# Node phases of a four-layer graph network: x and table written out apart, GpSimd copies the sums, activation tables fetched ahead of waits, x added at the end of a step

## The chip, the cores and the metric

The kernel runs on one core of a Trainium2 chip, as one program. The metric is device time in microseconds (us) of one execution, the median of repeated runs; lower is better. The engines are PE (TensorE), DVE (VectorE), ACT (ScalarE), POOL (GpSimd) and SP (SyncE, which here only issues DMAs and waits for them). Each runs its own list of instructions in order, and they meet through semaphores.

## The reference

12,500 nodes with 128 features pass through four residual graph layers over 212,500 edges. Each layer normalises the rows of x, applies a ReLU, gathers along the edges, sums per node, and adds to x:

```python
h = maximum(layernorm(x), 0); x = x + L0(h, edges, edge_attr_16, ...)   # attention, 4 heads, GELU, layernorm with scale and bias
h = maximum(layernorm(x), 0); x = x + L1(h, edges, edge_weight1, ...)   # weighted sum, GELU, matmul, bias, GELU
h = maximum(layernorm(x), 0); x = x + L2(h, edges, edge_attr_9, ...)    # tensor product, sum
h = maximum(layernorm(x), 0); x = x + L3(h, edges, ...)                 # mean, two matmuls, batch norm
```

## The kernel before, in words

Edge phases (`phase_attention`, `phase_sum`, `phase_tensor_product`) gather rows of a table in HBM and leave the sums per node in `sums`, transposed: features on partitions, 98 x 128 nodes along the free dimension. `aux` holds the denominators of the attention in layer 0.

Between two edge phases stands `phase_node`, three times (layer 0, 1, 2). This is the function that the change edits. It walks over the nodes in STEPS = 14 steps of BATCH = 7 blocks of 128 nodes, so a step's tile is 128 x 896. A step `it` does this:

- `gm` is a copy of 896 columns of `sums` (in layer 1 its GELU); in layer 0 `dens` is one of `aux` besides. ACT makes both.
- PE transposes `gm` into PSUM (`n_pT`), in layer 1 multiplies it by `w`; in layer 0 it transposes `dens` into `n_pden`. Event `nodes`.
- DVE makes `n_new` (layer 0) or `n_xc` (layer 1) of it: event `pre`. ACT applies the GELU in layers 0 and 1: event `act_`.
- In layer 0 DVE normalises `n_new`: statistics (L505, L509), `n_xc` (L1739), then `n_xout` (L1748), which also adds `n_xin`. In layers 1 and 2 the addition is one instruction (L1726). Event `xnew_`.
- `n_xout` is normalised: statistics, a square root on ACT (L525, `root_scalar`), a reciprocal and a bias (L517, L518), and a ReLU into `n_hout`. In layers 1 and 2 DVE makes `n_nrm` first (L1763). Events `ready`, `hnew`.
- In layer 2 PE transposes `n_hout` into `n_pH`, and ACT copies it to `aux` (`keep_turned`).
- SP waits for `hnew`, stores `n_xout` to the new x and `n_hout` to the next table (448 KB each), waits for both to land, and raises `kept`, on which DVE's addition and ACT's ReLU two steps later wait.
- POOL loads `n_xin` for the step two after the last `xnew_`; in layer 0 it then waits for the load and adds a row to it (L1594).

`in_pairs` gives every engine the same skewed loop: a turn handles the front of step `now` and the back of step `last`, the step before. ACT's table of functions must hold GELU or the square root when one is called; Relu and Copy work with either. A load of a table (ACT_TABLE_LOAD) is put in where the table changes, just ahead of the instruction that needs it.

Of the kernel before, what the change touches and what calls it, by code (L numbers as in the profile page):

```python
# [18 lines left out]
ACT = mybir.ActivationFunctionType  # L19
# [4 lines left out]
ds = bass.ds  # L24
# [1493 lines left out]
def phase_node(env, layer, xold, xnew, table, params):  # L1518
# [6 lines left out]
    with ExitStack() as ctx:  # L1525
# [21 lines left out]
            pH = ps("pH", [P, 1024])  # L1547
        counted = sem("counted")
        xl = [sem("xl0"), sem("xl1")]
        stored = [sem("stored0"), sem("stored1")]  # L1550
        loaded, chain, biased = sem("loaded"), sem("chain"), sem("biased")
        ev = {n: Event(sem(n)) for n in ("dens_", "gm_", "nodes", "pre", "act_", "xnew_", "ready", "hnew", "kept")}
        for n in ("varied", "rooted"):
            ev[n] = Event(sem(n), 2 if layer == 0 else 1)
        ev["rden_"] = Event(sem("rden_"), 2)
# [3 lines left out]
        with nc.Block() as block:  # L1559
            @block.sync  # L1560
            def _(sp):
                if layer == 0:
                    sp.dma_start(params["degrees"], aux[68:69, 0:NP]).then_inc(counted, 16)
                    sp.dma_start(row[:, 0, :], params["scale"].to_broadcast([P, D])).then_inc(loaded, 16)
                    sp.dma_start(row[:, 1, :], params["bias"].to_broadcast([P, D])).then_inc(loaded, 16)
                if layer == 1:
                    sp.dma_start(row[:, 0, :], params["b"].to_broadcast([P, D])).then_inc(loaded, 16)
                    sp.dma_start(w[:], params["W"]).then_inc(loaded, 16)
                ev["kept"].start(sp)
                with sp.Fori(0, STEPS // 2) as half:  # L1570
                    i = half * 2
                    for r in range(2):

                        ev["hnew"].wait(sp, i + r)
                        sp.dma_start(blocks_of(xnew, i + r), xout[:, r]).then_inc(stored[r], 16)
                        sp.dma_start(blocks_of(table, i + r), hout[:, r]).then_inc(stored[r], 16)
                        sp.wait_ge(stored[r], i * 16 + 32)
                        sp.sem_inc(ev["kept"].sem, 1)
                if layer == 0:
                    sp.wait_ge(counted, 16)  # L1580

            @block.gpsimd
            def _(pool):
                if layer == 0:
                    with pool.Fori(0, STEPS // 2) as half:
                        i = half * 2
                        for r in range(2):
                            ev["xnew_"].wait(pool, i + r - 2)
                            pool.nop(nofuse=True)
                            pool.dma_start(xin[:, r], blocks_of(xold, i + r)).then_inc(xl[r], 16)  # L1590
                            pool.wait_ge(xl[r], i * 8 + 16)
                            pool.wait_ge(loaded, 32)
                            pool.nop(nofuse=True)
                            nc.gpsimd.tensor_tensor(xin[:, r], xin[:, r], row[:, 1, :].unsqueeze(1).to_broadcast([P, BATCH, D]), ALU.add)\  # L1594
                                .then_inc(biased, 1)
                else:
                    load_blocks(nc, pool, ((xold, xin, xl),), ev["xnew_"])
# [37 lines left out]
            @block.scalar  # L1635
            def _(act):
                a = nc.scalar
                for n in ("rooted", "dens_", "gm_", "act_", "hnew", "hT_"):
                    ev[n].start(act)

                def keep_turned(it):
                    ev["hturned"].wait(act, it)
                    act.nop(nofuse=True)
                    a.activation(aux[:, ds(it * BC, BC)], pH[:, 0:BC], ACT.Copy).then_inc(ev["hT_"].sem, 1)

                def turn(now, last):
                    if now:

                        it, r = now
                        ev["nodes"].wait(act, it - 1)  # L1650
                        act.nop(nofuse=True)
                        a.activation(gm[:], sums[:, ds(it * BC, BC)], ACT.Gelu_apprx_tanh if layer == 1 else ACT.Copy)\  # L1652
                            .then_inc(ev["gm_"].sem, 1)
                        if layer == 0:
                            a.activation(dens[:], aux[0:68, ds(it * BC, BC)], ACT.Copy).then_inc(ev["dens_"].sem, 1)
                        if layer == 2 and not isinstance(it, int):
                            keep_turned(it - 2)
                    elif layer == 2:
                        keep_turned(STEPS - 2)
                    if last:  # L1660
                        lt, lr = last
                        root_scalar(nc, act, ev, lt, 1, mv[:, 0], s1 if layer == 0 else s, epsc)
                        if layer == 0:
                            root_scalar(nc, act, ev, lt, 2, mv[:, 1], s, epsc)
                    if now and layer < 2:

                        ev["pre"].wait(act, it)
                        ev["xnew_"].wait(act, it - 2)
                        if layer == 0:
                            a.activation(new[:, r], new[:, r], ACT.Gelu).then_inc(ev["act_"].sem, 1)  # L1670
                        else:
                            a.activation(new[:, r], xc[:], ACT.Gelu_apprx_tanh).then_inc(ev["act_"].sem, 1)
                    if last:
                        ev["ready"].wait(act, lt)
                        ev["kept"].wait(act, lt - 2)
                        if layer == 1:
                            a.activation(hout[:, lr, :, 0:32], nrm[:, :, 0:32], ACT.Relu)
                            a.activation(hout[:, lr, :, 32:D].rearrange("p b (i u) -> p b i u", i=3),
                                         nrm[:, :, 32:D].rearrange("p b (u i) -> p b i u", i=3), ACT.Relu)\
                                .then_inc(ev["hnew"].sem, 1)  # L1680
                        elif layer == 2:
                            a.activation(hout[:, lr], nrm[:], ACT.Relu).then_inc(ev["hnew"].sem, 1)
                        else:
                            norm_relu(nc, hout[:, lr], xout[:, lr], s).then_inc(ev["hnew"].sem, 1)

                in_pairs(nc, act, turn)
                if layer == 2:
                    keep_turned(STEPS - 1)

            @block.vector  # L1690
            def _(dve):
# [10 lines left out]
                def turn(now, last):  # L1702
# [18 lines left out]
                    def add(step, what):  # L1721

                        it, r = step
                        dve.wait_ge(xl[r], (it - r) * 8 + 16)
                        ev["kept"].wait(dve, it - 2)
                        v.tensor_tensor(xout[:, r], xin[:, r], what, ALU.add).then_inc(ev["xnew_"].sem, 1)  # L1726

                    def renew():
# [4 lines left out]
                    if last:  # L1733
                        it, r = last
                        c = Chain(dve, chain, it * links)
                        if layer == 0:
                            def centre():
                                for b in range(BATCH):
                                    ins = v.scalar_tensor_tensor(out=xc[:, b, :], in0=new[:, r, b, :], scalar=mv[:, 0, b, 0:1],  # L1739
                                                                 in1=row[:, 0, :], op0=ALU.subtract, op1=ALU.mult)  # L1740
                                c(ins)

                            ev["act_"].wait(dve, it)
                            c(norm_vector(nc, dve, c, ev, it, 1, new[:, r], stats, mv[:, 0], s1, take, centre))
                            dve.wait_ge(biased, it + 1)
                            ev["kept"].wait(dve, it - 2)
                            for b in range(BATCH):
                                ins = v.scalar_tensor_tensor(out=xout[:, r, b, :], in0=xc[:, b, :], scalar=s1[:, 8 + b:9 + b],  # L1748
                                                             in1=xin[:, r, b, :], op0=ALU.mult, op1=ALU.add)
                            ins.then_inc(ev["xnew_"].sem, 1)  # L1750
# [5 lines left out]
                        else:  # L1756
                            def both():
                                take()
                                renew()
                            c(norm_vector(nc, dve, c, ev, it, 1, xout[:, r], stats, mv[:, 0], s, both))  # L1760
                            ev["hnew"].wait(dve, it - 1)
                            for b in range(BATCH):
                                ins = v.tensor_scalar(nrm[:, b, :], xout[:, r, b, :], s[:, 8 + b:9 + b], s[:, 16 + b:17 + b],  # L1763
                                                      ALU.mult, ALU.add)
                            ins.then_inc(ev["ready"].sem, 1)
                        assert c.n == links, c.n
                    else:
                        take()
# [236 lines left out]
```

## Time and profile before

| | us |
|---|---|
| median of 3 runs (lowest, highest) | 9630.01 (9628.3, 9633.77) |
| the profiled execution's own time | 9637.17 |
| its span | 9635.5 |
| first and last start of the three node phases' x additions | 2650.0 to 2844.3; 4973.9 to 5126.6; 7271.8 to 7389.2 |
| busy over the span: PE, DVE, ACT, POOL | 5277.9, 5573.5, 2440.8, 6481.2 |

The busy times are means over phases with quite different limits. The change touches only the three stretches in the fourth row, about 200, 170 and 140 us long, so what counts is the length of one step in each, and what the engines wait for there.

### The profile page before, as it was taken

To read this page: it belongs to the slowest core of one execution; us is meant where nothing else is said; L and a number is where in the kernel's file an instruction comes from. 1 tells how busy PE (TensorE), PEld (TensorE's weight loads), DVE (VectorE), ACT (ScalarE), POOL (GpSimd) and SP (SyncE) were. 2 spreads that over 40 slices of the span, in tenths; PEclk is the share of its full clock that TensorE was granted. 3 is DMA by queue.
4 is the path that set the end of the run, shared out by engine and by line. 5 is a ranking of instruction groups with operands and counts; after the bars stand their busy time and mean duration, and the time that the engine had idled before them with its cause. 6 is when DMAs were issued, how large, how long until landed. Compare 5 with 4: busy or idle time off the path is not lost. (4 is left out here: it accounts for less than half of the span.)

```text
span 9635.5 us, 148504 instructions
## 1 busy us (share of the span) xinstructions
PE 5277.9 (55%) x37721; PEld 4676.9 (49%) x38033; DVE 5573.5 (58%) x18424; ACT 2440.8 (25%) x8016; POOL 6481.2 (67%) x6790
## 2 busy tenths in 40 slices
PE   6677777777713333333334777777773333333334
PEld 5555555556513333333334777777773333333333
DVE  6899999999862222222236888888884222222223
ACT  2466666666540000000013333333332000000001
POOL 2566666666527777777744777777772777777774
PEclk6899999999955555555557888888886555555556
DMA  5222222222132222222222222222223222222223
GB/s 195 57 49 49 48 49 49 49 49 49 43 86 53 53 53 53 53 53 53 53 71 78 59 60 59 59 60 59 59 59 97 53 53 53 53 53 53 53 53 104
DMA packets 485154, 587.47 MB, mean 61 GB/s; under 512 B 234979, under 2 KB 363559, under 8 KB 485069
## 3 DMA queue, kind: packets, MB, share of 16 engines
q0 software_dynamic: 227104, 500.09, 20.3%
q1 hardware_dynamic: 257742, 86.41, 3.6%
q14 instruction: 62, 0.51, 0.0%
q8 instruction: 22, 0.36, 0.0%
q10 hardware_dynamic: 224, 0.10, 0.0%
HBM read 520.64 MB, written 65.45 MB: 61 GB/s over the span
## 5 line engine op out<-in xcount | busy, mean ns | idle before, releaser
L471 POOL DMA_INDIRECT s_rows<-table,s_slots x3328 | 3162.0, 950 | 1095.6 <-issue 1003.9
L1329 PE MATMUL s_pagg<-s_hot,s_rows 128*128 128x128 f32 x6656 | 1546.7, 426 | 2693.5 <-DMA s_rows<-table,s_slots 2693.5
L1329 PEld LDWEIGHTS s_pagg<-s_hot,s_rows 128*128 128x128 f32 x6656 | 1440.2, 328 | 2800.0 <-issue 2800.0
L471 POOL DMA_INDIRECT a_rows<-table,a_slots x1664 | 1582.7, 951 | 783.4 <-issue 476.7
L471 POOL DMA_INDIRECT p_rows<-table,p_slots x1664 | 1582.3, 951 | 553.3 <-issue 506.9
L1498 PE MATMUL p_pagg<-p_hot,p_prod 128*128 128x128 f32 (+1 forms) x9984 | 1453.3, 318 | 545.6 <-issue 491.3
L1313 DVE TENSOR_TENSOR sums<-sums,s_pagg 128x128 f32 x416 | 120.1, 289 | 2799.3 <-PE s_pagg L1329 2799.3
L1498 PEld LDWEIGHTS p_pagg<-p_hot,p_prod 128*128 128x128 f32 (+1 forms) x9984 | 1418.5, 221 | 580.5 <-issue 580.5
L1098 DVE TENSOR_REDUCE a_tmax<-a_pz 128x4 f32<-128x512 f32 x1664 | 1132.5, 685 | 20.3 <-PE a_pz L908 9.1
L908 PE MATMUL a_pz<-a_partsT,a_pick 96*128 96x128 bf16 x6656 | 695.9, 230 | 168.4 <-DVE a_tmax L1098 114.3
L905 PE MATMUL a_pz<-a_ident,a_far 128*128 128x512 bf16 x1353 | 561.6, 415 | 217.4 <-DVE a_tmax L1098 123.9
L908 PEld LDWEIGHTS a_pz<-a_partsT,a_pick 96*128 96x128 bf16 x6656 | 554.5, 104 | 234.9 <-issue 56.0
L1406 ACT ACTIVATE p_prod<-p_rows,p_fac 128x128 f32<-128x128 f32 x1664 | 508.7, 388 | 598.9 <-DMA p_rows<-table,p_slots 598.9
L1881 ACT ACTIVATE sums<-l_py,l_par 128x896 f32 x14 | 14.1, 1008 | 2147.0 <-PE l_py L1856 2147.0
L1053 ACT ACTIVATE a_msg<-a_rows,a_msg 128x32 f32<-128x32 f32 x2496 | 551.6, 308 | 6.7
L1652 ACT ACT_TABLE_LOAD x1 | 1.3, 1283 | 2114.9 <-PEq L109 2114.9
L1436 DVE TENSOR_TENSOR p_odd<-p_rows,p_pfac 128x1024 f32<-128x1024 f32 x416 | 511.0, 1228 | 0.0
L1303 DVE TENSOR_SCALAR s_hot<-iotaf,s_rel,s_wts 128x128 f32<-128x128 f32 x1664 | 446.9, 367 | 26.9
L968 PE MATMUL a_pagg<-a_msg,a_hot 128*128 128x133 f32 x3328 | 438.9, 285 | 0.4 <-ACT a_hot L1029 0.4
L1436 DVE TENSOR_TENSOR p_even<-p_rows,p_pfac 128x1024 f32<-128x1024 f32 x208 | 254.0, 1221 | 283.9 <-DMA p_rows<-table,p_slots 283.9
L968 PEld LDWEIGHTS a_pagg<-a_msg,a_hot 128*128 128x128 f32 x3328 | 410.4, 196 | 0.6 <-issue 0.6
L905 PEld LDWEIGHTS a_pz<-a_ident,a_far 128*128 128x128 bf16 x1664 | 166.9, 100 | 420.3 <-DVE a_tmax L1098 244.3
(260 smaller groups left out, 7614.1 us busy)
## 6 DMA issues: line engine op xcount, KB each, us to landing
s_rows<-table,s_slots POOLq DMA_INDIRECT x3328
a_rows<-table,a_slots POOLq DMA_INDIRECT x1664
p_rows<-table,p_slots POOLq DMA_INDIRECT x1664
x<-n_xout SPq DMA_DIRECT2D x42, 448.0 KB
table<-n_hout SPq DMA_DIRECT2D x42, 448.0 KB
t_eft<-in_ef POOLq DMA_DIRECT2D x14, 960.0 KB
shx<-t_fac SPq DMA_DIRECT2D x14, 960.0 KB, 5.6
p_fac<-shx SPq DMA_DIRECT2D x208, 64.0 KB
```

The lines of the kernel that those rows point to most:

```text
L471: g.indirect_dma_start(rows[:, r, t, 0:width], None, table, bass.IndirectOffsetOnAxis(slots[:, r * G + t:r * G + t + 1], 0)).then_inc(land ...
L905: pe.matmul(pz[:, t % 3, :], far[:, r, t, :], ident4[:].rearrange("p h e -> p (h e)"), start=True, stop=False)
L908: ins = pe.matmul(pz[:, t % 3, h * P:(h + 1) * P], pick[:, t * H + h, :], partsT[:, r % 2], start=False, stop=(h == H - 1))
L968: ins = pe.matmul(pagg[:, 0:DW + 1], hot[:, t, :], msg[:, q, t, :], start=(t == 0), stop=(t == G - 1))
L1053: ins = a.activation(msg[:, q, t, h * HD:(h + 1) * HD], rows[:, r, t, h * HD:(h + 1) * HD], ACT.Copy, scale=msg[:, q, t, D + h:D + h + 1])
L1098: v_.tensor_reduce(tmax[:, :, t], pz[:, t % 3, :].rearrange("p (h e) -> p h e", h=H), AX, ALU.max)\
L1303: ins = v_.tensor_scalar(hot[:, q, t, :], iotaf[:], rel[:, q, t:t + 1], wts[:, ds(tile + t, 1)], ALU.is_equal, ALU.mult)
L1313: v_.tensor_tensor(sums[:, ds(node, P)], sums[:, ds(node, P)], pagg[:, q, 0:P], ALU.add).then_inc(ev["added"].sem, 1)
L1329: ins = pe.matmul(pagg[:, q, 0:P], rows[:, r, t, :], hot[:, q, t, :], start=(t == 0), stop=(t == G - 1))
L1406: ins = a.activation(prod[:, q, t, 0:D], rows[:, r, t, :], ACT.Copy, scale=fac[:, r, t, 0:1])
L1436: return v_.tensor_tensor(into[:], rows[:, r, :, 32 + 32 * i1:64 + 32 * i1].unsqueeze(2).to_broadcast([P, G, 4, 32]), pfac[:, q, 0:G, 4 + ...
L1498: ins = pe.matmul(pagg[0:w, q, b * P:(b + 1) * P], prod[:, q, t, o:o + w], hot[:, q, t, :], start=(t == 0), stop=(t == G - 1))
```

## The change

1. SP runs in the skewed order: it stores `n_xout` as soon as `xnew_` says so and the table of the step before after it, with two events (`xkept`, `tkept`) in place of `kept`.
2. In layers 0 and 2 POOL, not ACT, copies `gm` (and `dens`), between its DMA for `n_xin` and the rest.
3. On ACT one-column activations of `epsc` stand ahead of waits, so that the table is loaded before the wait; in layer 0 the second root moves behind the GELU.
4. In layer 1 DVE's x addition moves behind `n_nrm`.

```diff
+                def turn(now, last):
+                    if now:
+                        it, r = now
+                        ev["xnew_"].wait(sp, it)
+                        sp.dma_start(blocks_of(xnew, it), xout[:, r]).then_inc(xstored[r], 16)
+                    if last:
+                        lt, lr = last
+                        ev["hnew"].wait(sp, lt)
+                        sp.dma_start(blocks_of(table, lt), hout[:, lr]).then_inc(tstored[lr], 16)
+                    if now:
+                        sp.wait_ge(xstored[r], (it - r) * 8 + 16)
+                        sp.sem_inc(ev["xkept"].sem, 1)
+                    if last:
+                        sp.wait_ge(tstored[lr], (lt - lr) * 8 + 16)
+                        sp.sem_inc(ev["tkept"].sem, 1)
...
+                def copy_sums(it):
+                    ev["nodes"].wait(pool, it - 1)
+                    pool.nop(nofuse=True)
+                    nc.gpsimd.tensor_copy(gm[:], sums[:, ds(it * BC, BC)]).then_inc(ev["gm_"].sem, 1)
+                    if layer == 0:
+                        nc.gpsimd.tensor_copy(dens[:], aux[0:68, ds(it * BC, BC)]).then_inc(ev["dens_"].sem, 1)
...
                     if last:
                         lt, lr = last
+                        if layer == 1:
+                            a.activation(s[:, 41:42], epsc[:], ACT.Sqrt)
                         root_scalar(nc, act, ev, lt, 1, mv[:, 0], s1 if layer == 0 else s, epsc)
-                        if layer == 0:
-                            root_scalar(nc, act, ev, lt, 2, mv[:, 1], s, epsc)
                     if now and layer < 2:
-
+                        a.activation(s[:, 40:41], epsc[:], ACT.Gelu if layer == 0 else ACT.Gelu_apprx_tanh)
                         ev["pre"].wait(act, it)
...
                     if last:
+                        if layer == 0:
+                            a.activation(s[:, 41:42], epsc[:], ACT.Sqrt)
+                            root_scalar(nc, act, ev, lt, 2, mv[:, 1], s, epsc)
                         ev["ready"].wait(act, lt)
-                        ev["kept"].wait(act, lt - 2)
+                        ev["tkept"].wait(act, lt - 2)
...
                             def both():
                                 take()
-                                renew()
+                                if layer == 2:
+                                    renew()
...
                             ins.then_inc(ev["ready"].sem, 1)
+                            if layer == 1:
+                                renew()
```

ACT in the loop of layer 0, one turn, before (L525 is the square root, L1670 the GELU, L531 the ReLU):

```order
L1652 ACTIVATE n_gm<-sums 128x896
L1655 REGISTER_ALU
L1655 ACTIVATE n_dens<-aux 68x896
L113 ISA
L525 ACT_TABLE_LOAD
L525 ACTIVATE n_s<-n_mv,epsc 128x7
L113 REGISTER_ALU
L525 ACTIVATE n_s<-n_mv,epsc 128x7
L113 REGISTER_ALU
L1670 ACT_TABLE_LOAD
L1670 ACTIVATE n_new<-n_new 128x896
L531 ACTIVATE n_hout<-n_xout,n_s 128x128 x7
```

The same turn in the changed kernel (L1696 and L1705 are the one-column activations, L1700 the GELU):

```order
L525 ACTIVATE n_s<-n_mv,epsc 128x7
L1696 ACT_TABLE_LOAD
L1696 ACTIVATE n_s<-epsc 128x1
L113 REGISTER_ALU
L1700 ACTIVATE n_new<-n_new 128x896
L1705 ACT_TABLE_LOAD
L1705 ACTIVATE n_s<-epsc 128x1
L113 REGISTER_ALU
L525 ACTIVATE n_s<-n_mv,epsc 128x7
L531 ACTIVATE n_hout<-n_xout,n_s 128x128 x7
```

The two copies are gone, there are still two table loads a turn, each with a one-column activation behind it that waits for nothing, and the second root stands behind the GELU.

POOL in the loop of layer 0 in the changed kernel, one step (before, the two COPY rows were not there, and all else stood in this order):

```order
L1619 DMA n_xin<-in_x 128x7x128
L113 REGISTER_ALU
L1598 ISA
L1598 COPY n_gm<-sums 128x896
L1600 REGISTER_ALU
L1600 COPY n_dens<-aux 68x896
L1624 TENSOR_TENSOR n_xin<-n_xin,n_row 128x896
```

DVE in the loop of layer 1, one turn, as a piece of the difference:

```order
-L1719 TENSOR_TENSOR n_xc<-n_pT,n_row 128x896
-L1726 TENSOR_TENSOR n_xout<-n_xin,n_new 128x896
-L517 RECIPROCAL n_s<-n_s 128x7
-L125 REGISTER_ALU
-L518 SCALAR_TENSOR_TENSOR n_s<-n_mv,n_s 128x7
-L125 REGISTER_ALU
-L1763 TENSOR_SCALAR n_nrm<-n_xout,n_s 128x128 x7
+L1752 TENSOR_TENSOR n_xc<-n_pT,n_row 128x896
+L517 RECIPROCAL n_s<-n_s 128x7
+L125 REGISTER_ALU
+L518 SCALAR_TENSOR_TENSOR n_s<-n_mv,n_s 128x7
+L125 REGISTER_ALU
+L1797 TENSOR_SCALAR n_nrm<-n_xout,n_s 128x128 x7
+L1759 TENSOR_TENSOR n_xout<-n_xin,n_new 128x896
```

The addition into `n_xout`, which waits for ACT's GELU of the same step, stood between `n_xc` and the reciprocal and now stands last in the turn.

## Rows read from the trace of the kernel before

**Rows 1.** Waits in the steady stretches of layers 0, 1 and 2 (us in total, times, longest).

```profile
DVE n_rden L1710 <- PE n_pden L1622: 23.3, 12, 2.1
DVE n_stats L505 <- ACT n_new L1670: 23.1, 12, 1.9
...
DVE n_xc L1719 <- PE n_pT L1615: 47.7, 13, 6.2
DVE n_xout L1726 <- ACT n_new L1672: 22.5, 13, 2.6
...
DVE n_xout L1726 <- SPq L1578: 43.5, 11, 4.1
```

**Rows 2.** Timeline, layer 0, one step: start, length (us), engine, line.

```profile
2710.37 1.93 DVE L1748 SCALAR_TENSOR_TENSOR n_xout<-n_xc,n_s,n_xin 128x128 f32<-128x128 f32 x7
2713.01 0.93 POOL L1590 DMA_DIRECT2D n_xin<-in_x  x1 [8.40 <-DVE n_xout L1748]
2717.26 1.45 DVE L505 BATCH_NORM_STATS2 n_stats<-n_new 128x6 f32<-128x128 f32 x7 [1.93 <-ACT n_new L1670]
2717.59 2.07 POOL L1594 TENSOR_TENSOR n_xin<-n_xin,n_row 128x896 f32<-128x896 f32 x1 [3.65 <-DMA n_xin<-in_x]
2719.42 1.96 DVE L1739 SCALAR_TENSOR_TENSOR n_xc<-n_new,n_mv,n_row 128x128 f32<-128x128 f32 x7
2719.76 0.93 ACT L1652 ACTIVATE n_gm<-sums 128x896 f32 x1
...
2723.40 0.19 DVE L1710 TENSOR_SCALAR n_rden<-n_pden 128x28 f32<-128x28 f32 x1 [2.02 <-PE n_pden L1622]
2725.51 1.93 DVE L1748 SCALAR_TENSOR_TENSOR n_xout<-n_xc,n_s,n_xin 128x128 f32<-128x128 f32 x7
2730.11 1.28 ACT L1670 ACT_TABLE_LOAD   x1
```

**Rows 3.** Timeline, layer 0, an early step, `n_xc` and POOL's addition side by side.

```profile
2644.22 3.74 DVE L1739 SCALAR_TENSOR_TENSOR n_xc<-n_new,n_mv,n_row 128x128 f32<-128x128 f32 x7
2645.48 2.08 POOL L1594 TENSOR_TENSOR n_xin<-n_xin,n_row 128x896 f32<-128x896 f32 x1 [5.23 <-DMA n_xin<-in_x]
```

**Rows 4.** POOL's groups over the span: busy us, mean ns of one.

```profile
L287 POOL MEMSET sums<- 128x12672 f32 x1 | 11.5, 11533 | 0.0
```

**Rows 5.** Timeline, layer 1, two steps.

```profile
5024.28 0.94 ACT L1652 ACTIVATE n_gm<-sums 128x896 f32 x1
...
5035.47 0.93 ACT L1652 ACTIVATE n_gm<-sums 128x896 f32 x1
...
5039.92 1.09 DVE L1719 TENSOR_TENSOR n_xc<-n_pT,n_row 128x896 f32<-128x896 f32 x1 [3.73 <-PE n_pT L1615]
5041.11 1.28 ACT L1672 ACT_TABLE_LOAD   x1 [3.10 <-DVE n_xc L1719]
...
5043.58 1.09 DVE L1726 TENSOR_TENSOR n_xout<-n_xin,n_new 128x896 f32<-128x896 f32 x1 [2.57 <-ACT n_new L1672]
5047.08 0.39 ACT L1677 ACTIVATE n_hout<-n_nrm 128x224 f32<-128x224 f32 x1 [3.72 <-DVE n_nrm L1763]
...
5048.36 0.93 ACT L1652 ACTIVATE n_gm<-sums 128x896 f32 x1
```

**Rows 6.** Timeline, layer 2, one step, and the last addition, eight steps on.

```profile
7314.13 1.09 DVE L1726 TENSOR_TENSOR n_xout<-n_xin,n_pT 128x896 f32<-128x896 f32 x1 [3.92 <-SPq L1578]
...
7317.54 0.95 ACT L1682 ACTIVATE n_hout<-n_nrm 128x896 f32<-128x896 f32 x1 [5.06 <-DVE n_nrm L1763]
...
7318.64 1.73 PE L1630 MATMUL n_pH<-identf,n_hout 128*128 128x128 f32 x7 [5.95 <-ACT n_hout L1682]
...
7320.16 1.70 PE L1617 MATMUL n_pT<-identf,n_gm 128*128 128x128 f32 x7
...
7323.66 1.09 DVE L1726 TENSOR_TENSOR n_xout<-n_xin,n_pT 128x896 f32<-128x896 f32 x1 [4.11 <-SPq L1578]
...
7389.16 1.09 DVE L1726 TENSOR_TENSOR n_xout<-n_xin,n_pT 128x896 f32<-128x896 f32 x1 [3.95 <-SPq L1578]
```

More of the change, by code:

```diff
@@ L1549, in phase_node @@
         xl = [sem("xl0"), sem("xl1")]
-        stored = [sem("stored0"), sem("stored1")]
+        xstored = [sem("xstored0"), sem("xstored1")]
+        tstored = [sem("tstored0"), sem("tstored1")]
         loaded, chain, biased = sem("loaded"), sem("chain"), sem("biased")
-        ev = {n: Event(sem(n)) for n in ("dens_", "gm_", "nodes", "pre", "act_", "xnew_", "ready", "hnew", "kept")}
+        ev = {n: Event(sem(n)) for n in ("dens_", "gm_", "nodes", "pre", "act_", "xnew_", "ready", "hnew", "xkept", "tkept")}
         for n in ("varied", "rooted"):
@@ L1568, in _ @@
                     sp.dma_start(w[:], params["W"]).then_inc(loaded, 16)
[L1569 to L1578, printed above, removed]
+                ev["xkept"].start(sp)
+                ev["tkept"].start(sp)
+                def turn(now, last):
[13 more added lines that the diff above has]
+                        sp.sem_inc(ev["tkept"].sem, 1)
+                in_pairs(nc, sp, turn)
                 if layer == 0:
@@ L1583, in _ @@
             def _(pool):
-                if layer == 0:
+                def copy_sums(it):
[4 more added lines that the diff above has]
+                        nc.gpsimd.tensor_copy(dens[:], aux[0:68, ds(it * BC, BC)]).then_inc(ev["dens_"].sem, 1)
+                if layer != 1:
+                    ev["gm_"].start(pool)
+                    ev["dens_"].start(pool)
+                if layer == 2:
                     with pool.Fori(0, STEPS // 2) as half:
@@ L1590, in _ @@
                             pool.dma_start(xin[:, r], blocks_of(xold, i + r)).then_inc(xl[r], 16)
+                            copy_sums(i + r)
+                elif layer == 0:
+                    with pool.Fori(0, STEPS // 2) as half:
+                        i = half * 2
+                        for r in range(2):
+                            ev["xnew_"].wait(pool, i + r - 2)
+                            pool.nop(nofuse=True)
+                            pool.dma_start(xin[:, r], blocks_of(xold, i + r)).then_inc(xl[r], 16)
+                            copy_sums(i + r)
                             pool.wait_ge(xl[r], i * 8 + 16)
@@ L1637, in _ @@
                 a = nc.scalar
-                for n in ("rooted", "dens_", "gm_", "act_", "hnew", "hT_"):
+                for n in ("rooted", "act_", "hnew", "hT_"):
                     ev[n].start(act)
+                if layer == 1:
+                    ev["gm_"].start(act)
                 def keep_turned(it):
@@ L1649, in turn @@
                         it, r = now
[L1650 to L1655, printed above, removed]
+                        if layer == 1:
+                            ev["nodes"].wait(act, it - 1)
+                            act.nop(nofuse=True)
+                            a.activation(gm[:], sums[:, ds(it * BC, BC)], ACT.Gelu_apprx_tanh).then_inc(ev["gm_"].sem, 1)
                         if layer == 2 and not isinstance(it, int):
@@ L1661, in turn @@
                         lt, lr = last
+                        if layer == 1:
+                            a.activation(s[:, 41:42], epsc[:], ACT.Sqrt)
                         root_scalar(nc, act, ev, lt, 1, mv[:, 0], s1 if layer == 0 else s, epsc)
-                        if layer == 0:
-                            root_scalar(nc, act, ev, lt, 2, mv[:, 1], s, epsc)
                     if now and layer < 2:
+                        a.activation(s[:, 40:41], epsc[:], ACT.Gelu if layer == 0 else ACT.Gelu_apprx_tanh)
                         ev["pre"].wait(act, it)
@@ L1724, in add @@
                         dve.wait_ge(xl[r], (it - r) * 8 + 16)
-                        ev["kept"].wait(dve, it - 2)
+                        ev["xkept"].wait(dve, it - 2)
                         v.tensor_tensor(xout[:, r], xin[:, r], what, ALU.add).then_inc(ev["xnew_"].sem, 1)
@@ L1745, in turn @@
                             dve.wait_ge(biased, it + 1)
-                            ev["kept"].wait(dve, it - 2)
+                            ev["xkept"].wait(dve, it - 2)
                             for b in range(BATCH):
@@ L1758, in both @@
                                 take()
-                                renew()
+                                if layer == 2:
+                                    renew()
                             c(norm_vector(nc, dve, c, ev, it, 1, xout[:, r], stats, mv[:, 0], s, both))
@@ L1765, in turn @@
                             ins.then_inc(ev["ready"].sem, 1)
+                            if layer == 1:
+                                renew()
                         assert c.n == links, c.n
```

## The prediction, made before the changed kernel ran

> **What bounds the kernel now.** I read the page for the whole, then the waits of each node phase, then its timeline step by step. Most of the span is edge phases that the change does not touch; three node phases of 14 steps are left, and in each one chain of handovers sets the step.
>
> Layer 0: DVE is nearly always at work, and waits twice a step, for PE's transposes of `dens` (23.3 us in 12 steps) and for ACT's GELU (23.1 in 12) [rows 1]. The timeline [rows 2] says why. The step is 2725.51 - 2710.37 = 15.14 us. ACT copies `gm` only after the ReLU of the step before, so PE is late and DVE idles 2.02. The GELU's table load (2730.11, 1.28 us) stands behind the second root, so DVE idles 1.93.
>
> Layer 1: nothing is full. Two steps take 5048.36 - 5024.28 = 24.08 us, 12.04 on average [rows 5]. The ring is `gm` (ACT), 14 matmuls, `n_xc`, the GELU, the addition, reciprocal and bias and `n_nrm`, the ReLU, and the next `gm`. DVE waits 22.5 us for the GELU in 13 steps [rows 1], 2.57 in every second step, when the table load comes after the wait for `n_xc`, and about 1.0 in the others.
>
> Layer 2: the step is (7389.16 - 7314.13) / 8 = 9.38 us [rows 6], and the addition waits 43.5 us in 11 steps for SP [rows 1], 3.95 each: SP must see both stores land before it raises `kept`.
>
> **Layer 2 after.** x is stored right after the addition and alone decides `xkept`, so that wait goes. What is late next is PE: the transposes into `n_pT` stand behind those of `n_hout`. From the addition's start to the ReLU 3.41, to PE 1.10, to its second group 1.52, that group 1.70, and some 0.07 to the next addition: 7.8 [rows 6]. I take 7.9, as lengths vary a little. 11 steps x (9.38 - 7.9) = 16. POOL's copy of `gm` has from one `nodes` to PE's second group, 6.0 us of cover; it runs beside the addition. The last x store no longer shares the end of the phase with the table's, and the first steps lose ACT's late `gm`: 3 more, an estimate with ends 0 and 5. Together 19.
>
> **Layer 1 after.** The GELU and the addition leave the ring. `gm` to `n_xc` 4.45 (5035.47 to 5039.92); `n_xc` 1.01 up to the reciprocal, taken from its 1.09 length; addition's end to ReLU 2.49 (5043.58 + 1.01 to 5047.08); ReLU to `gm` 1.28 [rows 5]. That is 9.23; I use 9.2. Cover: the GELU (0.95) lies beside DVE's 2.4 us of reciprocal to `n_nrm`; the addition and the next statistics (1.09 + 1.45 + 0.6) end 3.2 after `n_nrm`, while `n_xc` comes some 5.9 after it, so DVE still waits over 2 us for PE. ACT's turn grows by two one-column activations (at most 0.3 each, the nearest being the seven-column root) but totals under 7.3 us of 9.2, both table loads being ahead of their waits. If that cover went, the addition's 1.1 us would come back. 12 steps x 2.84 = 34; the first step and the end of the phase, estimated, 2 (0 to 4). Together 36.
>
> **Layer 0 after.** Both of DVE's waits go: 15.14 - 2.02 - 1.93 = 11.19. ACT: the GELU starts right after `pre`, with its table in; the second root comes when statistics are ready, with its table in. ACT's seven ReLUs end before the next first root is missed. PE: `gm` and `dens` are copied right after POOL's DMA. Against the start of `n_xout`: DMA 2.64 to 3.57, two copies to about 5.4, transposes done at 6.5, needed at 9.1. What is new is POOL beside DVE. One copy's cost lies between POOL's memset, 11533/12672 = 0.91 ns an element, so 0.8 us [rows 4], and its two-input addition, 2.07 us [rows 2]; I take 0.9, nearer the memset, since a copy has one input. On this clock the two copies take 3.6 to 5.4, and L518 (two SBUF inputs) falls due at about 4.7. The addition on POOL falls at 7.2 (2717.59 - 2710.37) or up to a microsecond later, as its load now shares the DMA engines with two stores. DVE's `n_xc` moves up from 9.05 to 9.05 - 1.93 = 7.12, and lasts to 9.1. So they collide in every step, where before POOL's addition fell on the statistics. The price is in the trace: where they met, `n_xc` took 3.74 us against 1.96 [rows 2, 3], 1.8 more. The price of a copy on L518 is 0 to 0.7 us, and I take 0.4. Step 11.2 + 1.8 + 0.4 = 13.4; ends 11.2 (they miss each other) and 14.2 (copies as dear as the addition, 1.0 on L518). 12 x (15.14 - 13.4) = 21; the last turn, without its late GELU, and the earlier last store give 3, the first `gm` behind POOL's DMA takes 1. Together 23, between 10 and 50.
>
> The Trainium skill (SBUF — State Buffer, SBUF: two separate sides) says that a GpSimd operation that reads SBUF and a VectorE one with two SBUF inputs lock each other out for a whole instruction. By that rule, with which rows 3 agree (1.8 us lost beside a 2.08 us addition), the change's copies and its earlier `n_xc` pay; were the ports free, the sum would be that of a step of 11.2 us. The skill (GPSIMD Engine Reference, 4.1 Engine selection) holds one-input work on GpSimd to be roughly line rate, about 1.03 cycles at 1.2 GHz by its section 3, an estimate of 0.8 us for a copy; no row here shows one.
>
> **Sum.** 23 + 36 + 19 = 78 us. The profiled execution took 9637.2, so 9559; it stands 7.2 above the median, so 9552. The extra semaphore operations are issued by engines that wait anyway.
>
> **Rivals.**
>
> A, the collision misses. If `n_xin` lands over 2 us later than now because two stores are under way, POOL's addition starts after `n_xc` and meets work with at most one SBUF input. The step in layer 0 is 11.2 to 12.2, a further 12 x 1.2 to 2.2 = 14 to 26 us: about 9530. For it: three transfers of 448 KB are issued within a microsecond. Against it: a load alone needs 3.65 us after its issue [rows 2], and two more would have to cost it more than half as much again.
>
> B, the contention is dearer: slow copies, L518 and `n_xc` both blocked whole, and the load late enough to block the second part. Step 14.2 to 14.8; layer 0 gives 4 to 12: about 9567. For it: the rows of POOL's addition are the only POOL arithmetic here. Against: the memset [rows 4].
>
> C, the waits come back in layers 1 and 2. In layer 1 two stores and a load start within 1 us in each step; if they need more than 9 us, SP's next x store slips and `xkept` gates the addition again. Now two stores are seen landed 5.1 us after the ReLU's end (7318.49 to 7323.6) [rows 6], so this would need nearly double. It would leave some 25 to 35 us in all: about 9600, or no change that can be measured if layer 0 gains nothing either.
>
> D, slower. The copies on POOL set the step: in layer 0 the ring of DMA, two copies, `dens` transposes, L1710 to the end of `n_xout` is about 3.6 + 2C + 1.1 + 2.1 us for a copy of C, as it goes from one `n_xout` start to the next. That is 15.14 for C = 4.2. To eat what layers 1 and 2 give, 55 us over 12 steps, or 4.6 us a step, C has to be 6.5, three times POOL's two-input addition on the same tile. Then the kernel ends above 9630. Against it stand both rows.
>
> **How the numbers follow.** The case of the sum has 0.55 (its own range 9535 to 9570), A 0.2 (9515 to 9538), B 0.12 (9560 to 9582), C 0.1 (9585 to 9630, half of it within 0.2% of 9630), D 0.03 and more. Below 9520 and above 9585 no more than 0.2 is left: low 9520, high 9585. A measurement of this kernel can tell about 0.2%, 19 us, from no change. Faster by more: 0.55 + 0.2 + 0.12 + 0.05 = 0.92; same 0.05; slower 0.03.
>
> **What would show it.** In the changed profile: layer 0 steps of 13.4, no wait of L1743 for PE and none of the statistics for the GELU, one of the seven `n_xc` instructions about 2 us long in each step beside POOL's addition; COPY groups with a mean near 900 ns; layer 1 steps of 9.2 in both parities, every table load ahead of its wait, DVE's `n_xc` still waiting for PE; layer 2 steps of 7.9, its addition released by PE, not by SP. It is wrong if a copy costs several microseconds, if `n_xc` keeps its 1.96 us, or if SP shows up again as the releaser of an addition.

## The result, and the profile after

| | us |
|---|---|
| changed kernel, median of 4 (lowest, highest) | 9519.89 (9513.11, 9520.3) |
| kernel before, beside it, median of 4 | 9629.15 (9626.53, 9633.77) |
| ratio, 95% interval | 0.9884 (0.9867 to 0.9901) |
| the profiled execution, and its span | 9520.19, 9518.5 |

The change saves 109 us, 1.2%, where 78 were forecast, and the median lies just under the lower end of the range, 9520. Run again beside other kernels (below) it came to 9527.26 against 9625.92, 99 us less. The direction and the mechanisms of layers 1 and 2 held. In layer 0 a collision that was forecast for every step failed to come in eleven of twelve, and the phase gave 43.4 us where 23 were forecast.

To see where the time went I measured each node phase in both traces: in layer 0 from its first DMA to SP's load of `pairs` in the phase behind it, in layer 1 from the load of `n_w` to that of `p_w`, in layer 2 from POOL's first load of `n_xin` to the next load of `pairs`.

| us | before | changed | gain | forecast |
|---|---|---|---|---|
| layer 0 | 226.99 | 183.57 | 43.4 | 23 |
| layer 1 | 177.26 | 138.49 | 38.8 | 36 |
| layer 2 | 139.68 | 122.60 | 17.1 | 19 |
| sum | | | 99.3 | 78 |

The two profiled executions are 117.0 us apart. The other 17.7 fell in phases that the change does not touch, 10.2 of it ahead of the first node phase, which begins at 2631.00 in one trace and at 2620.82 in the other. Over the ten traces of this study that start lies between 2619.65 and 2638.80, and the two latest starts (2638.36 and 2638.80) belong to kernels that differ from the changed one only inside the node phases. I take it for variation and no effect of the change.

The waits in the steady stretches of layers 0, 1 and 2, to be held against [rows 1]:

```profile
DVE n_s L517 <- ACT n_s L525: 3.7, 10, 0.4
DVE n_stats L505 <- DVE n_xout L1781: 1.0, 5, 0.2
...
DVE n_xc L1752 <- PE n_pT L1645: 32.4, 12, 4.4
...
DVE n_xout L1759 <- PE n_pT L1647: 25.1, 10, 2.5
```

The first two rows are layer 0, the third is layer 1, the last is layer 2. In layer 0 DVE no longer waits for PE's `dens` transposes or for the GELU; all that is left is 0.37 us a step for the root, which it had before too, and 0.2 in every second step. In layer 1 it waits only for the matmuls, in layer 2 for PE and no longer for SP.

One step of layer 0 in the changed kernel, as in [rows 2] (start, length, engine, line):

```profile
2676.96 1.93 DVE L1781 SCALAR_TENSOR_TENSOR n_xout<-n_xc,n_s,n_xin 128x128 f32<-128x128 f32 x7
...
2679.07 0.38 SPq L1577 DMA_DIRECT2D x<-n_xout  x1
...
2679.55 0.51 SPq L1581 DMA_DIRECT2D table<-n_hout  x1
2679.61 0.93 POOL L1619 DMA_DIRECT2D n_xin<-in_x  x1 [2.79 <-DVE n_xout L1781]
2680.53 0.94 POOL L1598 COPY n_gm<-sums 128x896 f32 x1
...
2681.40 0.94 POOL L1600 COPY n_dens<-aux 68x896 f32 x1
...
2681.81 0.56 DVE L518 SCALAR_TENSOR_TENSOR n_s<-n_mv,n_s 128x7 f32<-128x7 f32 x1
...
2684.44 1.93 DVE L1772 SCALAR_TENSOR_TENSOR n_xc<-n_new,n_mv,n_row 128x128 f32<-128x128 f32 x7
...
2686.20 2.10 POOL L1624 TENSOR_TENSOR n_xin<-n_xin,n_row 128x896 f32<-128x896 f32 x1 [3.86 <-DMA n_xin<-in_x]
...
2688.51 0.62 DVE L1781 SCALAR_TENSOR_TENSOR n_xout<-n_xc,n_s,n_xin 128x128 f32<-128x128 f32 x2
```

The step is 2688.51 - 2676.96 = 11.55 us, forecast 13.4. The copies take 0.94 (forecast 0.9) and lie where they were placed, and L518, which meets one, takes 0.56 instead of 0.17: 0.4, as taken. But `n_xc` keeps its 1.93. POOL's addition starts 9.24 us after `n_xout`, when `n_xc`, from 7.48 to 9.41, is all but done. Two stores and the load are issued within 0.6 us, and the load lands 5.66 after its issue is through (2680.54 to 2686.20), where alone it took 3.65 [rows 2].

Only the first step of the loop is another. No table is ready to be stored there, so one store stands beside the load:

```profile
2639.84 1.93 DVE L1781 SCALAR_TENSOR_TENSOR n_xout<-n_xc,n_s,n_xin 128x128 f32<-128x128 f32 x7
...
2642.47 0.92 POOL L1619 DMA_DIRECT2D n_xin<-in_x  x1 [6.41 <-DVE n_xout L1781]
...
2647.65 3.74 DVE L1772 SCALAR_TENSOR_TENSOR n_xc<-n_new,n_mv,n_row 128x128 f32<-128x128 f32 x7
2648.01 2.18 POOL L1624 TENSOR_TENSOR n_xin<-n_xin,n_row 128x896 f32<-128x896 f32 x1 [2.81 <-DMA n_xin<-in_x]
```

The load lands 4.62 us after its issue (2643.39 to 2648.01), the addition starts 8.17 after `n_xout`, `n_xc` takes 3.74, and this step is 13.78 long. The eleven others are 11.55 to 11.79.

Layer 1, one step against [rows 5], and the two additions of layer 2 against [rows 6]:

```profile
4964.14 1.08 DVE L1759 TENSOR_TENSOR n_xout<-n_xin,n_new 128x896 f32<-128x896 f32 x1
...
4965.55 0.93 ACT L1685 ACTIVATE n_gm<-sums 128x896 f32 x1
...
4970.01 1.09 DVE L1752 TENSOR_TENSOR n_xc<-n_pT,n_row 128x896 f32<-128x896 f32 x1 [2.55 <-PE n_pT L1645]
...
4971.53 1.88 DVE L1797 TENSOR_SCALAR n_nrm<-n_xout,n_s 128x128 f32<-128x128 f32 x7
4973.33 1.08 DVE L1759 TENSOR_TENSOR n_xout<-n_xin,n_new 128x896 f32<-128x896 f32 x1
...
7196.58 1.09 DVE L1759 TENSOR_TENSOR n_xout<-n_xin,n_pT 128x896 f32<-128x896 f32 x1 [2.52 <-PE n_pT L1647]
...
7204.54 1.09 DVE L1759 TENSOR_TENSOR n_xout<-n_xin,n_pT 128x896 f32<-128x896 f32 x1 [2.54 <-PE n_pT L1647]
```

The steps are 9.19 (forecast 9.2) and 7.96 (forecast 7.9). In both the engine that ends DVE's wait is PE.

### The profile page after: what moved, and what is told of

It reads as the page before. It is cut to its first block and busy times, and to the rows that moved or that the text cites. A ratio compares the mean times of both kernels' runs of the same rounds, so it can differ in the third digit from the quotient of the medians.

```text
span 9518.5 us, 148648 instructions
## 1 busy us (share of the span) xinstructions
PE 5272.0 (55%) x37721; PEld 4671.3 (49%) x38033; DVE 5568.5 (59%) x18424; ACT 2411.9 (25%) x8030; POOL 6509.7 (68%) x6832
## 5 line engine op out<-in xcount | busy, mean ns | idle before, releaser
L1685 ACT ACT_TABLE_LOAD x1 | 1.3, 1283 | 2111.4 <-PEq L109 2111.4
```

## The experiments

Each kernel is the changed one with one edit, and each ratio is against the kernel before, run beside it (9624.7 for the first four, 9625.92 for the rest).

**Table store first.** This asks whether the two engines would collide if the load landed earlier.

```diff
-                    if now:
+                    if now and layer != 0:
                         (wait for xnew_, store x)
                     if last:
                         (wait for hnew, store the table)
+                    if now and layer == 0:
+                        (wait for xnew_, store x)
```

> The changed kernel, but in layer 0 SP issues the table store of the step before as soon as its rows are ready, some 6 us ahead of the x store, so that only one store is under way beside the load of n_xin. Theory 1: the addition on POOL costs 1.8 us whenever it falls on n_xc, and the changed kernel escapes this only because its load lands 2 us later behind two stores (addition at 9.2 us after the start of n_xout, n_xc from 7.5 to 9.4, step 11.6). Then here the addition starts at 7.2 to 8.5, one instruction of n_xc takes about 2.1 us, the layer 0 step is 13.0 to 13.5 and the whole is 17 to 22 us slower than the changed kernel. Theory 2: the two engines do not disturb each other in the loop (what was seen in an early step was something else). Then the step stays 11.6 and the time the same.

Measured: 9544.76 us, ratio 0.9918 (0.9901 to 0.9934); layer 0 phase 203.53 us, 20.0 more than the changed kernel. Layer 0's timeline:

```profile
2692.78 1.93 DVE L1787 SCALAR_TENSOR_TENSOR n_xout<-n_xc,n_s,n_xin 128x128 f32<-128x128 f32 x7
...
2695.41 0.93 POOL L1625 DMA_DIRECT2D n_xin<-in_x  x1 [5.98 <-DVE n_xout L1787]
...
2700.29 3.74 DVE L1778 SCALAR_TENSOR_TENSOR n_xc<-n_new,n_mv,n_row 128x128 f32<-128x128 f32 x7
2700.63 2.20 POOL L1630 TENSOR_TENSOR n_xin<-n_xin,n_row 128x896 f32<-128x896 f32 x1 [2.48 <-DMA n_xin<-in_x]
2701.05 0.37 SPq L1583 DMA_DIRECT2D table<-n_hout  x1
...
2706.26 0.88 DVE L1787 SCALAR_TENSOR_TENSOR n_xout<-n_xc,n_s,n_xin 128x128 f32<-128x128 f32 x3
```

With one store beside it the load lands 4.29 us after its issue (2696.34 to 2700.63), the addition starts 7.85 after `n_xout`, `n_xc` takes 3.74, and the step is 13.48. This is the collision that the prediction priced, 1.8 us, here in all twelve steps.

**The same without POOL's addition.** The bias row of layer 0's norm is left out of the result.

```diff
-                            nc.gpsimd.tensor_tensor(xin[:, r], xin[:, r], row[:, 1, :].unsqueeze(1).to_broadcast([P, BATCH, D]), ALU.add)\
-                                .then_inc(biased, 1)
+                            pool.sem_inc(biased, 1)
```

> As the table-first kernel, with the addition on POOL in layer 0 left out (the bias row is not added, all else is computed). Theory 1: with nothing on POOL to meet n_xc the step is 11.5 to 11.7 whenever the load lands, some 20 us less than table-first in all. Rival: the order of the stores itself slows the step (SP held up, or x kept too late for the addition on DVE); then the step stays where table-first has it, about 13.2.

Measured: 9522.5 us, ratio 0.9892 (0.9876 to 0.9909); layer 0 phase 180.33 us, 23.2 less than table-first.

```profile
2687.27 1.93 DVE L1786 SCALAR_TENSOR_TENSOR n_xout<-n_xc,n_s,n_xin 128x128 f32<-128x128 f32 x7
...
2694.79 1.93 DVE L1777 SCALAR_TENSOR_TENSOR n_xc<-n_new,n_mv,n_row 128x128 f32<-128x128 f32 x7
```

`n_xc` is back at 1.93, and the starts of `n_xout` are 11.68 and 11.56 apart. From the first `n_xout` to the thirteenth table-first takes 161.54 us and this kernel 139.74: 21.8 less, twelve times 1.8. The other 1.4 lie ahead of the first `n_xout`. So the order of the stores costs nothing by itself: the 20 us that table-first loses to the changed kernel are the meeting of the addition and `n_xc` in eleven more steps. Theory 2 and the rival fall.

The same rows show how little room the late load has on its other side. `n_xout` needs POOL's addition, which in the changed kernel ends 11.34 us after the start of `n_xout`, and the next `n_xout` starts at 11.55. In the one step in which it ended at 11.64 the step was 11.79, against 11.70 for the same step here, where there is no addition to wait for.

**Stores together, as before.** This takes only the split of the stores away.

```diff
-                in_pairs(nc, sp, turn)
+                (the loop before: wait for hnew, store x, store the table, wait for both, then raise xkept and tkept)
```

> The changed kernel with SP as before: x and table of a step stored together after the ReLU, both awaited. Layer 2: the addition waits for SP again, step 9.4 instead of 7.95, 16 us. Layer 1: step 9.15 as it is. Layer 0: the stores start about 6 us after n_xout and are through before the next load, so the load is alone and lands early; by theory 1 the addition meets n_xc and the step is 13.0 to 13.5, 17 to 22 us more; by theory 2 it stays 11.6. In all 36 to 42 us over the changed kernel by theory 1, 17 to 20 by theory 2.

Measured: 9573.17 us, ratio 0.9944 (0.9927 to 0.996), some 46 to 53 us more than the changed kernel's two medians. By phases: layer 0 202.15 (+18.6), layer 1 140.64 (+2.2), layer 2 139.60 (+17.0, the whole gain of that phase gone, with SP again the releaser), 38 in all. One step of its layer 0, and one addition of its layer 2:

```profile
2704.90 2.07 POOL L1617 TENSOR_TENSOR n_xin<-n_xin,n_row 128x896 f32<-128x896 f32 x1 [1.80 <-DMA n_xin<-in_x]
2705.20 3.50 DVE L1765 SCALAR_TENSOR_TENSOR n_xc<-n_new,n_mv,n_row 128x128 f32<-128x128 f32 x7
...
7247.34 1.09 DVE L1752 TENSOR_TENSOR n_xout<-n_xin,n_pT 128x896 f32<-128x896 f32 x1 [3.81 <-SPq L1581]
```

In layer 0 `n_xc` took 3.27 to 3.75 us. The split of the stores is thus worth as much in layer 0 as in layer 2. In layer 0, 16.7 of the 18.6 us lie between the first and the last `n_xout`, where the split pushes the load out of the way, and 2.0 behind the last one. The profiled execution is 58.6 us longer than the changed kernel's, and 18.0 of what goes beyond 38 lie ahead of the first node phase; for the executions behind the medians no trace shows where the 8 to 15 us beyond 38 lie.

**No one-column activations.** This asks whether it matters that the tables are loaded ahead of the waits.

```diff
                         if layer == 1:
-                            a.activation(s[:, 41:42], epsc[:], ACT.Sqrt)
...
-                        a.activation(s[:, 40:41], epsc[:], ACT.Gelu if layer == 0 else ACT.Gelu_apprx_tanh)
...
-                            a.activation(s[:, 41:42], epsc[:], ACT.Sqrt)
                             root_scalar(nc, act, ev, lt, 2, mv[:, 1], s, epsc)
```

> The changed kernel without the one-column activations: the table loads are placed behind waits wherever the next real activation has one; the order of roots and GELU stays. If the early loads matter in layer 0, the second root comes 1.3 us later in each step, step 12.9, 14 to 17 us in all. In layer 1 the GELU is no longer in the ring, so its late load should be covered by n_nrm: step 9.15. Rival: moving the second root behind the GELU is all that matters and the load hides: no difference.

Measured: 9524.57 us, ratio 0.9897 (0.988 to 0.9913); phases 183.90, 138.42 and 122.72, within 0.4 of the changed kernel's in each. The rival holds: the activations do nothing in this kernel. ACT in layer 0 of this kernel:

```profile
2702.43 1.28 ACT L1697 ACT_TABLE_LOAD   x1 [2.91 <-DVE n_new L1743]
2703.72 0.95 ACT L1697 ACTIVATE n_new<-n_new 128x896 f32<-128x896 f32 x1
2704.69 1.28 ACT L525 ACT_TABLE_LOAD   x1
```

The load for the root is ahead of the root's wait even so, right behind the GELU. The GELU's is behind its wait in every second turn, but the GELU has slack there. What freed DVE of its wait for the GELU was then the new order, the second root behind the GELU. This is reached by elimination: no run puts the old order alone back.

**The changed kernel again**, for the size of the whole, beside the next three.

> The changed kernel once more, beside the next three kernels. The three node phases are 99.3 us shorter in its trace than in the trace before (43.4, 38.8 and 17.1), and its untouched phases happened to be 17.7 shorter in that one execution. If the untouched phases only vary from execution to execution, the medians are 97 to 104 us apart; if the change reaches them too, about 109 to 117.

Measured: 9527.26 us, ratio 0.9898 (0.9883 to 0.9913), 98.7 us less than before; phases 183.44, 138.69, 122.19. This fits the first reading, that the untouched phases only vary and the change is worth what its three phases show.

**ACT copies `gm` and `dens` again.** This takes POOL's copies away and keeps the rest.

```diff
-                    ev["nodes"].wait(pool, it - 1)
-                    nc.gpsimd.tensor_copy(gm[:], sums[:, ds(it * BC, BC)]).then_inc(ev["gm_"].sem, 1)
...
+                        ev["nodes"].wait(act, it - 1)
+                        a.activation(gm[:], sums[:, ds(it * BC, BC)], ACT.Gelu_apprx_tanh if layer == 1 else ACT.Copy)\
+                            .then_inc(ev["gm_"].sem, 1)
```

> The changed kernel with gm and dens copied by ACT again, at the head of its turn, all else kept. Layer 0: the copies stand behind the seven ReLUs, PE is done with dens at 11.1 us after the start of n_xout where DVE wants it at 9.5; L518 is free again (0.17 us in place of 0.56). Step 13.2, 17 to 20 us more in all. Layer 2: gm is ready at 5.3 us after the addition, PE wants it at 6.0, step 7.95 as it is. If POOL's contention cost more than the wait that it removed, the kernel would instead be faster than the changed one.

Measured: 9549.41 us, ratio 0.9915 (0.9902 to 0.9929), 22 more than the changed kernel; layer 0 phase 204.92 (+21.5), layer 2 123.21 (+1.0). Two rows of its layer 0:

```profile
2710.75 0.19 DVE L1738 TENSOR_SCALAR n_rden<-n_pden 128x28 f32<-128x28 f32 x1 [2.38 <-PE n_pden L1645]
2712.57 0.17 DVE L518 SCALAR_TENSOR_TENSOR n_s<-n_mv,n_s 128x7 f32<-128x7 f32 x1
```

DVE waits 2.38 us for `dens` again (21.4 in 10 steps), L518 is back at 0.17. The copies on POOL cost 0.4 a step and save about 2. DVE does not wait for the GELU here, so it was not the copies that freed it of that wait. The run also settles why the load is late: from the second step on it lands 5.5 to 5.9 us after its issue with no copy behind it on POOL, as in the changed kernel, so the copies do not delay it, and the stores remain.

**Layer 1's addition early again.** This asks how much of layer 1's gain is the place of the addition.

```diff
-                                if layer == 2:
-                                    renew()
+                                renew()
...
-                            if layer == 1:
-                                renew()
```

> The changed kernel with layer 1's addition between n_xc and the reciprocal again. The GELU (0.95) and the addition (1.1) are back in the ring: step 11.2 in both parities in place of 9.15, 24 to 26 us more in all. If the gain of layer 1 came from the tables instead, the step stays near 9.15.

Measured: 9559.2 us, ratio 0.9928 (0.9915 to 0.9942), 32 more than the changed kernel; layer 1 phase 168.77 (+30.1). The starts of `n_xc` are 11.54 and 11.26 apart, 11.4 on average where I expected 11.2. Two of its additions:

```profile
4964.16 1.09 DVE L1759 TENSOR_TENSOR n_xout<-n_xin,n_new 128x896 f32<-128x896 f32 x1 [1.29 <-ACT n_new L1702]
...
4975.43 1.09 DVE L1759 TENSOR_TENSOR n_xout<-n_xin,n_new 128x896 f32<-128x896 f32 x1 [1.01 <-ACT n_new L1702]
```

The place of the addition gives 30.1 of layer 1's 38.8 us. This kernel's layer 1 is still 8.5 us shorter than before, with the addition where it was. Before, the addition waited 2.57 us for the GELU in every second step, here 1.29: the difference, 1.28, is the length of a table load. So with the GELU in the ring the early table seems to be worth 1.28 us in every second step, an estimate of 7.7 us in six such steps; no run takes it away there. Once the GELU is out of the ring it is worth nothing (no one-column activations, above).

**Two more rings cut.** A ring is a chain of handovers between engines that ends where it began, one step later, and so sets the length of a step. This version, which might beat both, takes one more piece out of it in layer 1 (`gm`) and in layer 2 (the transposes of `n_hout`).

```diff
 # ACT, layer 1
+                        if layer == 1 and not (isinstance(it, int) and it == STEPS - 1):
+                            make_gm(it + 1)
                         ev["pre"].wait(act, it)
...
 # PE, layer 2: n_pT of this step first, then n_pH of the step before last
+                    if layer == 2 and now and not isinstance(now[0], int):
+                        turn_h(now[0] - 2, now[1])
```

> The changed kernel with two rings cut. Layer 1: ACT makes gm of the next step as soon as PE has read the last, ahead of the GELU of this one. Layer 2: PE's transposes of n_pT for the next step stand ahead of those of n_hout of the step before last. If the rings through gm and through PE set the steps, DVE does now: layer 1 step 6.8 to 7.5, layer 2 step 5.8 to 6.5, 37 to 53 us less than the changed kernel. Rival: three transfers of 448 KB a step (4.8 us at 287 GB/s, and some 2 us to land) or SP's turn set the step: layer 1 stays at 7.5 to 8.5 and layer 2 at 7 to 8, 10 to 30 us less, with SP or a DMA as releaser of the additions.

Measured: 9487.44 us, ratio 0.9852 (0.9837 to 0.9867), 40 less than the changed kernel beside it, the fastest of all. Layer 1 phase 110.54 (-28), its steps 6.9 to 7.1; layer 2 phase 110.27 (-12), its steps 7.2, longer than the 5.8 to 6.5 expected. Layer 2 of this kernel:

```profile
7208.15 0.29 ACT L525 ACTIVATE n_s<-n_mv,epsc 128x7 f32<-128x7 f32 x1
7208.47 0.20 DVE L517 RECIPROCAL n_s<-n_s 128x7 f32<-128x7 f32 x1 [1.25 <-ACT n_s L525]
...
7208.91 2.53 DVE L1818 TENSOR_SCALAR n_nrm<-n_xout,n_s 128x128 f32<-128x128 f32 x7
...
7209.15 0.93 POOL L1598 COPY n_gm<-sums 128x896 f32 x1 [0.27 <-PE n_pT L1647]
```

Neither SP nor a DMA is to blame. The root now stands behind ACT's copy of `n_pH` and DVE waits 1.25 us for it, and POOL's copy, which used to lie beside the addition, has slid under `n_nrm`, which takes 2.53 us instead of 1.9. What the layer 2 step would be without these two was not tried.

## Why the prediction was wrong

- **Layer 0's collision**, "they collide in every step", is the step that failed. Its price was right: `n_xc` takes 3.74 us when it meets the addition, as predicted from [rows 3], and table-first, which makes them meet, costs 20 us. What failed is the time of the load: "or up to a microsecond later". Behind two stores it lands 2.0 later (5.66 against 3.65 us), enough to clear `n_xc` in eleven steps of twelve; the first step, with one store, collides as forecast. The other steps are 11.6, not 13.4, and eleven times 1.8 is 19.8 of the 20.4 us that the phase gave beyond the forecast. The prediction itself had named `n_xc` keeping its 1.96 us as a sign of being wrong. This was rival A, with 0.2. My ground against it, that two stores would have to cost the load over half as much again, was no ground: they cost it 55%. An overlap with a length of 1.93 and an edge known to a microsecond deserved more even chances.
- **The prices beside it** held: a copy 0.94 (0.9), L518 0.4 (0.4), POOL's copies in time for PE.
- **The tables** were credited in part wrongly. I let each wait go because its table was in; without the one-column activations nothing changes. In layer 0 the order of root and GELU is what is left as the cause, and in layer 1 the GELU is out of the ring. The waits went as forecast, but not for the reason that the forecast gave first, and that much was luck.
- **Layer 1** held: step 9.2, 38.8 us for 36. **Layer 2** held: step 7.95, 17.1 for 19; PE took SP's place as foreseen.
- **The sum** had no term for variation in untouched phases, which was 17.7 us between the two traces. The first series came out 109 below, the second 99. The three phases alone put the kernel at 9630.0 - 99.3 = 9530.7, and the second series at 9527.26, both inside the range; it took the 20 us of layer 0 and some 10 of variation together to bring the first median to 9519.89.

The Trainium skill (SBUF — State Buffer, SBUF: two separate sides) calls the port pair that VectorE and GpSimd share an exclusive lock, held for a whole instruction. The runs agree: `n_xc` loses 1.8 us beside a 2.1 us addition, with two SBUF inputs on both sides, and nothing once the addition is left out.

## What to carry to other kernels

When two engines share a port, ask not only what a meeting costs but when each side arrives: here a later transfer made the kernel faster, and an earlier table store alone cost 20 us. A transfer's time to land has to be read with the transfers that will be issued beside it. In a ring of engines, first move out what the next step does not need (the addition in layer 1 was worth 30 us), and test prefetches by taking them away.

## What the runs showed of the hardware that was not expected

- The 448 KB load of layer 0 landed 3.65 us after its issue alone (3.4 to 4.1 over the steps before), 4.29 with one store of that size issued beside it (4.0 to 5.1 over table-first's steps), and 5.66 with two (5.6 to 6.0 over the changed kernel's).
- POOL's copy of 128x896 f32, 0.93 us, made seven TENSOR_SCALAR of DVE with one SBUF tensor input take 2.53 us instead of 1.9, about 0.6 more. The prediction had taken work with at most one SBUF input to be free of any price. The statistics of DVE kept their 1.45 beside POOL's addition [rows 2].
- The Trainium skill (ScalarE: Activation LUTs, What ACT_TABLE_LOAD costs) puts a switch of tables at 1283 ns and some 1380 ns more to drain. Here the load takes 1.28 us and the next activation starts 0.01 behind it (2702.43 + 1.28 to 2703.72), and a load starts 0.02 behind the activation ahead of it (2703.72 + 0.95 to 2704.69). The trace does not agree with the second figure, so the measurement stands: two switches a step cost 2.6 us of ACT.
